# Eight graphs through attention, three graph convolutions and attention again: a third bank for transposed probabilities and another order of work at the seams

## The chip, the cores and the metric

The kernel runs on one Trainium2 chip, on 8 cores, each with eight of the 64 graphs and with all the weights; nothing passes between cores. The metric is the device time of the slowest core in microseconds. On each core TensorE (PE) multiplies and transposes into eight PSUM banks, VectorE (DVE), ScalarE (ACT) and GpSimd (POOL) work element by element, and SyncE (SP) issues nearly all DMAs. Every engine takes its own instructions in order; semaphores order them across engines.

## The reference, cut to what matters

`x` is 64 x 128 x 384, `adj` 64 x 128 x 128. Five layers follow each other, each on `h = relu(layernorm(x))`:

```
x = x + attention(h, adj, adj)            # 12 heads of 32: softmax(q k * scale + 2 adj) v, then Wo, bias
x = x + convolution(h, adj, L1)           # one layer
x = x + convolution twice(h, adj, L2)     # the second on the result of the first
x = x + attention(h, adj)                 # the bias is adj, once

def convolution(h):
    a = softmax(h @ h.T / sqrt(384))
    attn = a * adj / (sum(a * adj) + 1e-10)
    ctx = upper(attn) @ (h @ Wl.T + bl) + diag(attn) * (h @ Ws.T + bs) + lower(attn) @ (h @ Wr.T + br)
    return relu(layernorm(ctx) * gamma + beta)
```

## The kernel before

All is written by hand for each engine, in one order that holds for all cores; the waits are semaphores with constant values. The layers are five passes. A pass of attention handles graphs `a` = 0 to 7 (the last pass 8 to 15), one step each (`attention_step` on every engine); the convolutions are 24 steps `c` (`convolution_step`). fp32 products are made of three products of split operands (`product`, lines 349 to 351): each operand has a rounded high part and a low rest. Weights pass through two raw buffers: a DMA, a rounding (`round_weight`), and the rest (`split_weight`), and the raw buffer is loaded again when the rest is made. `SPLIT_IN_STEP` says in which step a matrix is rounded and split: 4, 5 and 6, those of the first convolution, in steps 5, 6 and 7. In these steps ScalarE rounds them and GpSimd makes the rest.

One step of attention for graph `a`: TensorE transposes the normalised probabilities in three chunks of four heads (`transpose_probs`, line 481), VectorE or ScalarE copies each chunk from its bank to SBUF (`keep_probsT`; `PROBS_BY_VECTOR` lists those of VectorE), TensorE multiplies with the values (`weigh_values`, line 495), ScalarE rounds the heads (`round_headsT`, line 763), VectorE makes their rest (`split_headsT`, line 1151), TensorE projects them in the next step (`project_out`, lines 349 to 351 with `headsT`), VectorE adds the residual (`keep_y`, line 1164), to which GpSimd has added the bias (`add_out_bias`, line 978). For the graphs behind, VectorE inverts the sums of the softmax (`invert_sums`, lines 1137 and 1139), GpSimd multiplies the probabilities (`normalise_probs`, line 985, three operations), TensorE projects the values two graphs ahead (`project_v`) and VectorE keeps them (`keep_v`, line 1110).

Banks: the chunks of transposed probabilities, the values and some others take turns in two banks, 4 and 5 (`PAIR_USES` is the list of uses; a use waits until the use two places before is read: `wait_free`). Scores have banks 0 to 3, heads bank 6, y bank 7. Bank 1 becomes the bank of the right side in the convolution, bank 3 that of the attention matrix u.

At the seam between steps 5 to 7 and the first convolution, further work lies in the same steps: the moments of x for the next layer's h on VectorE (`moments_in_step`, line 1070 on), the deviation on GpSimd (`deviation_in_step`, lines 942 and 948), h on ScalarE (`normalise_of_step`, line 717), the transposes of the first h (`transpose_g`, `keep_gT`, `split_gT`), its product with itself (`gram`, line 612), the exponentials and the attention matrix of graph 0 (`conv_max`, `conv_exponentials`, `attention_rows` with `denom`, line 1279), its transpose and split into triangles (`transpose_attn`, `split_attn`, lines 1260 to 1264), and the projections to the left, right and own side (`project_left`, `project_right`, `project_own`).

## Time and profile before

| | |
|---|---|
| time, median of 3 runs | 365.02 us (364.75 to 365.94) |
| time of the profiled execution | 365.1 us |
| its span, slowest of 8 cores | 363.0 us (the cores: 360.7 to 363.0) |
| TensorE busy | 343.8 us, 95% |
| VectorE busy | 274.2 us, 76% |
| ScalarE busy | 215.5 us, 59% |
| GpSimd busy | 177.4 us, 49% |
| granted TensorE clock | 9 tenths or more in all 40 slices |
| chain of work that ended last | PE 70%, DVE 15%, ACT 10%, issue 3% |

The span is that of the slowest core, from its first to its last instruction; the time has 2.1 us more around it. A row of a timeline has the start, the duration, the engine, the line, the operation with what it writes and reads, and in square brackets how long the engine was idle before it and what ended that. Ends of matmuls are modelled and overlap; the distance between starts is what counts. Names of tiles are without buffer numbers there, so that all eight banks read `bank`; some names cover two tensors in one memory (`odd_high` and `odd_low` are also the transposed h of the convolution, `qT` also its sides).

### The profile page before, as it was taken

To read this page: it belongs to the slowest core of one execution; us is meant where nothing else is said; L and a number is where in the kernel's file an instruction comes from. 1 tells how busy PE (TensorE), PEld (TensorE's weight loads), DVE (VectorE), ACT (ScalarE), POOL (GpSimd) and SP (SyncE) were. 2 spreads that over 40 slices of the span, in tenths; PEclk is the share of its full clock that TensorE was granted. 3 is DMA by queue.
4 is the path that set the end of the run, shared out by engine and by line. 5 is a ranking of instruction groups with operands and counts; after the bars stand their busy time and mean duration, and the time that the engine had idled before them with its cause. 6 is when DMAs were issued, how large, how long until landed. Compare 5 with 4: busy or idle time off the path is not lost.

```text
span 363.0 us, 7698 instructions; the slowest of 8 cores (360.7 to 363.0 us)
## 1 busy us (share of the span) xinstructions
PE 343.8 (95%) x2524; PEld 300.2 (83%) x2524; DVE 274.2 (76%) x1068; ACT 215.5 (59%) x724; POOL 177.4 (49%) x254
## 2 busy tenths in 40 slices
PE   4998999998889999999999999999999999999995
PEld 3887778886678899899989998998988787798784
DVE  4738789996577988777778776787873397899944
ACT  3556887998535255445654522654443478799941
POOL 2144344577963557644554541476521225267580
PEclk9999999999999999999999999999999999999999
DMA  7943500000240038040018022003002000000001
GB/s 192 243 123 85 157 0 3 3 2 2 67 132 0 1 64 79 35 129 4 0 26 149 2 68 64 3 1 108 2 0 67 0 3 1 2 24 24 35 33 67
DMA packets 13079, 18.12 MB, mean 50 GB/s; under 512 B 880, under 2 KB 13040, under 8 KB 13040
## 3 DMA queue, kind: packets, MB, share of 16 engines
q1 hardware_dynamic: 12896, 17.44, 19.8%
q8 instruction: 21, 0.34, 0.4%
q10 hardware_dynamic: 144, 0.20, 0.2%
q14 instruction: 18, 0.15, 0.1%
HBM read 16.06 MB, written 1.57 MB: 49 GB/s over the span
## 4 chain that ended last, share of the span: by engine, by line
PE 70%; DVE 15%; ACT 10%; issue 3%; DMA 1%; POOL 0%; SPq 0%; DVEq 0%
PE bank L349 16%; PE bank L351 15%; PE bank L350 15%; ACT probs L750 6%; PE bank L612 4%; PE bank L627 4%; DVE probs L1121 4%; PE bank L625 4%; ACT probsT L759 2%; PE bank L481 2%; PE bank L463 2%; PE bank L602 2%; DVE row_abs L1131 2%; DMA x<-x_in 1%; PE bank L671 1%
## 5 line engine op out<-in xcount | busy, mean ns | idle before, releaser
L349 PE MATMUL bank<-weights_high,odd_high 128*128 128x384 f32 x240 | 82.7, 344 | 0.0
L351 PE MATMUL bank<-weights_high,odd_low 128*128 128x384 f32 x240 | 80.6, 336 | 0.0
L350 PE MATMUL bank<-weights_low,odd_high 128*128 128x384 f32 x240 | 80.5, 335 | 0.0
L750 ACT ACTIVATE probs<-probs,neg_row_max 128x128 f32<-128x128 f32 x192 | 74.6, 398 | 6.3 <-DVE row_abs L1131 6.3
L985 POOL TENSOR_TENSOR probs<-probs,inv_kept 128x512 f32<-128x512 f32 x48 | 48.6, 1041 | 48.9 <-DVE inv_kept L1139 48.9
L859 ACT ACTIVATE probsT<-bank,o_sum 128x384 f32<-128x384 f32 x24 | 14.0, 583 | 72.1 <-DVE bank L1303 72.1
L1121 DVE CUSTOM_DVE_ANT_0 probs<-adj,bank 128x128 f32<-128x128 f32 x192 | 43.5, 281 | 6.6 <-PE bank L463 6.4
L349 PEld LDWEIGHTS bank<-weights_high,odd_high 128*128 128x128 f32 x240 | 45.2, 188 | 0.2 <-issue 0.2
L350 PEld LDWEIGHTS bank<-weights_low,odd_high 128*128 128x128 f32 x240 | 45.1, 188 | 0.0
L351 PEld LDWEIGHTS bank<-weights_high,odd_low 128*128 128x128 f32 x240 | 45.0, 188 | 0.0
L1008 POOL TENSOR_SCALAR o_var_eps<-o_squares,denom_eps 128x1 f32<-128x1 f32 x24 | 6.3, 265 | 66.4 <-ACT probsT L859 66.4
L750 ACT ACTIVATION_READ_ACCUMULATOR probs<-probs,neg_row_max 128x1 f32 x192 | 37.5, 196 | 0.0
L1131 DVE TENSOR_REDUCE row_abs<-probs 128x4 f32<-128x512 f32 x48 | 32.7, 683 | 1.3
L481 PE MATMUL bank<-consts,probs 128*128 128x128 f32 x192 | 28.0, 280 | 3.8 <-DVE probsT L1147 2.7
L942 POOL TENSOR_TENSOR rstd<-var_eps,minus_half 128x1 f32<-128x1 f32 x32 | 17.6, 549 | 27.0 <-DVE var_eps L1081 25.3
L481 PEld LDWEIGHTS bank<-consts,probs 128*128 128x128 f32 x192 | 20.6, 141 | 9.7 <-issue 8.5
L969 POOL TENSOR_TENSOR weights_low<-weights,weights_high 128x384 fp32r<-128x384 f32 x27 | 27.0, 1015 | 0.0
L1303 DVE SCALAR_TENSOR_TENSOR bank<-own,diag,bank 128x384 f32<-128x384 f32 x24 | 14.9, 623 | 15.1 <-PE bank L627 15.0
L1255 DVE TENSOR_TENSOR qT<-bank,vectors 128x384 f32<-128x384 f32 x48 | 26.3, 548 | 0.1
L759 ACT COPY probsT<-bank 128x512 f32<-128x512 f32 x38 | 21.1, 584 | 8.6 <-PE bank L481 8.6
L717 ACT ACTIVATE hs<-x,shift,rstd 128x384 f32<-128x384 f32 x32 | 22.1, 701 | 6.9 <-POOL shift L948 5.5
L1003 POOL TENSOR_TENSOR odd_low<-qT,odd_high 128x384 fp32r<-128x384 f32 x24 | 24.4, 1017 | 2.5 <-ACT odd_high L847 2.4
(106 smaller groups left out, 816.4 us busy)
## 6 DMA issues: line engine op xcount, KB each, us to landing
weights<-weight SPq DMA_DIRECT2D x17, 576.0 KB, 4.7
vectors<-vector SPq DMA_DIRECT2D x19, 192.0 KB, 7.8
x<-x_in SPq DMA_DIRECT2D x8, 192.0 KB, 7.4
y_out<-x SPq DMA_DIRECT2D x8, 192.0 KB, 1.9
adj<-adj_in SPq DMA_DIRECT2D x2, 256.0 KB, 10.2
consts<-consts_in ACTq DMA_DIRECT2D x1, 192.0 KB, 3.1
```

The lines of the kernel that those rows point to most:

```text
L349: pe.matmul(to, left_high, right_high, start=c == 0, stop=False)
L350: pe.matmul(to, left_high, right_low, start=False, stop=False)
L351: return pe.matmul(to, left_low, right_high, start=False, stop=c == CHUNKS - 1)
L481: mm = pe.transpose(probsT_bank(a, m)[:, g * 128:(g + 1) * 128], probs[:, a % AHEAD, m * PER_CHUNK + g], ident)
L750: ins = act.activation(probs[:, a % AHEAD, h], probs[:, a % AHEAD, h], ACT.Exp, scale=-1.0, bias=neg_row_max[:, a % AHEAD, h:h + 1], accum ...
L759: act.copy(flat(probsT[:, m]), probsT_bank(a, m)[:, :]).then_inc(probsT_kept_act, 1)
L969: ins = pool.tensor_tensor(weights_low[:, s, k], weights[:, i % RAW, k], weights_high[:, s, k].bitcast(F32), ALU.subtract)
L985: pool.tensor_tensor(probs[:, a % AHEAD, at], probs[:, a % AHEAD, at], inv_kept[:, a % AHEAD, at].unsqueeze(2).to_broadcast([128, PER_CHUN ...
L1003: pool.tensor_tensor(flat(gT_low[:, c % PARTS]), flat(gT[:, c % 2]), flat(gT_high[:, c % PARTS]).bitcast(F32), ALU.subtract).then_inc(gT_s ...
L1121: ins = dve.tensor_tensor_reduce(out=probs[:, a % AHEAD, h], in0=adj[:, a % GRAPHS], in1=score_bank[g][:, m * NODES:(m + 1) * NODES], scal ...
L1131: dve.tensor_reduce(row_abs[:, a % AHEAD, at], probs[:, a % AHEAD, at], AX.X, ALU.max, apply_absolute_value=True).then_inc(abs_found, 1)
L1255: dve.tensor_tensor(to[:], from_bank[:, 0:FEATURES], vector(pass_of_conv(c), v), ALU.add).then_inc(kept, 1)
```

## The change

It has four parts.

1. In the last two steps of a pass of attention (graphs 6 and 7, 14 and 15) the third chunk of transposed probabilities no longer takes its turn in banks 4 and 5. It gets a bank of the scores: bank 1 in the first pass, bank 3 in the last. Graph 6 (14) waits only for the scores to be kept, graph 7 (15) for the copy of the third chunk of the graph before; `project_right(0)`, whose bank is bank 1, waits for the last copy. In these two steps ScalarE now copies chunk 0, which VectorE copied.
2. In steps 5 to 7 of both passes VectorE keeps y and splits the heads before all else; the moments and the inversion of the sums follow.
3. Matrices 4, 5 and 6 are split by VectorE; matrix 4 is also rounded by it, in step 5, behind the moments and ahead of the values of graph 7. GpSimd has no weight to split at the seam.
4. The second and third h of the convolution are normalised later: on ScalarE behind the exponentials of the first attention matrix, one before and one after the rounding of matrix 6. Their deviations, and the biases of graphs 5 and 6, come one step later on GpSimd, behind the normalisation of the next graph's probabilities. In convolution step 0 VectorE splits the attention matrix first, then the heads of graph 7, y of graph 6 and the left side.

```
-PROBS_BY_VECTOR = ((5, 1), (6, 0), (6, 2), (7, 0), (7, 2))
+PROBS_BY_VECTOR = ((5, 1), (6, 2), (7, 2))
...
+        def third_apart(t, m):
+            return t >= GRAPHS - VALUES_AHEAD and m == CHUNKS - 1
...
-                steps += [("t", t, m) for m in range(CHUNKS)]
+                steps += [("t", t, m) for m in range(CHUNKS) if not third_apart(t, m)]
...
         def probsT_bank(a, m):
+            if third_apart(a % GRAPHS, m):
+                return score_bank[3] if a >= GRAPHS else score_bank[1]
             return bank_of(a // GRAPHS, "t", a % GRAPHS, m)
...
             def transpose_probs(a, m):
                 pe.wait_ge(probs_ready, CHUNKS * a + m + 1)
-                wait_free(a // GRAPHS, "t", a % GRAPHS, m)
+                if not third_apart(a % GRAPHS, m):
+                    wait_free(a // GRAPHS, "t", a % GRAPHS, m)
+                elif a % GRAPHS == GRAPHS - VALUES_AHEAD:
+                    pe.wait_ge(scores_kept, CHUNKS * GRAPHS * (a // GRAPHS + 1))
+                else:
+                    wait_probsT(a - 1, m)
...
             def project_right(c):
+                if c == 0:
+                    wait_probsT(GRAPHS - 1, CHUNKS - 1)
...
ScalarE, attention_step:
-                keep_probsT(a, 0)
+                if t + VALUES_AHEAD < GRAPHS:
+                    keep_probsT(a, 0)
...
-                    if u in SPLIT_IN_STEP:
-                        round_weight(SPLIT_IN_STEP[u])
                     return
                 round_headsT(a - 1)
                 if t + VALUES_AHEAD < GRAPHS:
                     exponentials(a + 2, 1)
-                keep_probsT(a, 1)
+                else:
+                    keep_probsT(a, 0)
                 if a == GRAPHS - 2:
                     keep_gT(0)
+                keep_probsT(a, 1)
                 keep_probsT(a, 2)
...
                 if u == FIRST_CONV - 1:
-                    round_weight(SPLIT_IN_STEP[u])
                     conv_exponentials(0)
+                    normalise_of_step(u - 2)
                 if FIRST_CONV - VALUES_AHEAD <= u < FIRST_CONV:
-                    normalise_of_step(u - 1)
-                if u == FIRST_CONV - 2:
                     round_weight(SPLIT_IN_STEP[u])
                 if a == LAST:
                     round_last_headsT()
                 elif t + 1 == GRAPHS:
+                    normalise_of_step(u - 1)
                     round_headsT(a)
...
GpSimd, attention_step (and in convolution_step, behind split_gT(1), + deviation_in_step(u - 1)):
-                add_out_bias(a)
-                if GRAPHS - 3 <= u < FIRST_CONV:
-                    split_weight(SPLIT_IN_STEP[u])
-                    deviation_in_step(u)
+                if GRAPHS - 3 < a < GRAPHS:
+                    add_out_bias(a - 1)
+                    deviation_in_step(u - 1)
+                if a != GRAPHS - 3 and a != GRAPHS - 2:
+                    add_out_bias(a)
...
VectorE, attention_step:
-                if a == GRAPHS - 3:
-                    moments_in_step(u - 1)
                 if t > 1:
                     keep_y(a - 2)
-                if t + 1 < GRAPHS and t + AHEAD >= GRAPHS:
-                    invert_sums(a + 1)
-                keep_probsT(a, 0)
                 split_headsT(a - 1)
-                if t + AHEAD < GRAPHS:
+                if a == GRAPHS - 3:
+                    moments_in_step(u - 1)
+                if t + 1 < GRAPHS:
                     invert_sums(a + 1)
...
-                elif t + VALUES_AHEAD < GRAPHS:
+                elif a == GRAPHS - 3:
+                    moments_in_step(u)
+                    round_weight(SPLIT_IN_STEP[u])
+                    split_weight(SPLIT_IN_STEP[u])
+                if GRAPHS - AHEAD <= t < GRAPHS - VALUES_AHEAD:
                     keep_v(a + VALUES_AHEAD)
...
-                if GRAPHS - 3 <= u < FIRST_CONV:
+                if GRAPHS - 2 <= u < FIRST_CONV:
+                    split_weight(SPLIT_IN_STEP[u])
                     moments_in_step(u)
...
VectorE, convolution_step:
+                if c == 0:
+                    split_attn(0)
+                    split_headsT(GRAPHS - 1)
+                    keep_y(GRAPHS - 2)
                 keep_side(c, left, left_bank, BL, left_made, left_kept)
                 if c == 0:
-                    split_attn(0)
```

What VectorE does from the copy of chunk (5,1) to the heads of graph 5, in steps 5 and 6; `values` are those of graph 7, `x<-bank7` is y of graph 4. Before:

```order
L1147 COPY probsT<-bank5 128x512 [waits probsT_made]
L1110 TENSOR_TENSOR values<-bank5,vectors 128x384 [waits v_made]
L1070 BN_STATS stats<-x 128x6 [waits rstd_done,y_kept]
L1055 MEMSET spare 128x1 [waits bn_done]
L1075 BN_AGGR moments<-stats 128x2
L1080 TENSOR_SCALAR neg_mean<-moments 128x1 [waits mv_done]
L1081 TENSOR_SCALAR var_eps<-moments 128x1
L1164 TENSOR_TENSOR x<-bank7,x 128x384 [waits y_made,res_made]
L1137 RECIPROCAL inv_sum<-row_sum 128x12 [waits exp_done]
L1139 SCALAR_TENSOR_TENSOR inv_kept<-row_abs,inv_sum 128x12 [waits sums_inverted]
L1147 COPY probsT<-bank4 128x512 [waits probsT_made]
L1151 TENSOR_TENSOR headsT_low<-bank6,headsT_high 128x384 [waits headsT_rounded]
```

And in the change:

```order
L1163 COPY probsT<-bank5 128x512 [waits probsT_made]
L1086 BN_STATS stats<-x 128x6 [waits rstd_done,y_kept]
L1071 MEMSET spare 128x1 [waits bn_done]
L1091 BN_AGGR moments<-stats 128x2
L1096 TENSOR_SCALAR neg_mean<-moments 128x1 [waits mv_done]
L1097 TENSOR_SCALAR var_eps<-moments 128x1
L1107 CAST weights_high<-weights 128x1152 [waits weight_loaded4]
L1112 TENSOR_TENSOR weights_low<-weights,weights_high 128x1152 [waits weight_rounded4]
L1126 TENSOR_TENSOR values<-bank5,vectors 128x384 [waits v_made]
L1180 TENSOR_TENSOR x<-bank7,x 128x384 [waits y_made,res_made]
L1167 TENSOR_TENSOR headsT_low<-bank6,headsT_high 128x384 [waits headsT_rounded]
```

The moments stand before the values, the cast and the split of matrix 4 are new between them, and the heads come before the inversion and before any copy.

GpSimd from the normalisation of graph 6 on; the `x` rows are the biases, `odd_low` the rest of the first transposed h, `rstd` and `shift` the deviation. Before:

```order
L985 TENSOR_TENSOR probs<-probs,inv_kept 128x512 x2
L978 TENSOR_TENSOR x<-x,vectors 128x384 [waits h_made]
L959 TENSOR_TENSOR weights_low<-weights,weights_high 128x1152 [waits weight_rounded4]
L942 TENSOR_TENSOR rstd<-var_eps,minus_half 128x1 [waits var_done,h_made]
L948 TENSOR_TENSOR shift<-neg_mean,rstd 128x1 [waits pow_done]
L1003 TENSOR_TENSOR odd_low<-qT,odd_high 128x384 [waits gT_rounded]
L985 TENSOR_TENSOR probs<-probs,inv_kept 128x512 [waits sums_guarded]
```

And in the change:

```order
L999 TENSOR_TENSOR probs<-probs,inv_kept 128x512 x2
L1018 TENSOR_TENSOR odd_low<-qT,odd_high 128x384 [waits gT_rounded]
L999 TENSOR_TENSOR probs<-probs,inv_kept 128x512 [waits sums_guarded]
L999 TENSOR_TENSOR probs<-probs,inv_kept 128x512 x2
L992 TENSOR_TENSOR x<-x,vectors 128x384 [waits h_made]
L956 TENSOR_TENSOR rstd<-var_eps,minus_half 128x1 [waits var_done,h_made]
```

Between the normalisations of graphs 6 and 7 there is now only the rest of the first h; the bias of graph 5 and the deviation have moved behind that of graph 7.

TensorE's three chunks of graphs 14 and 15 in the last pass, without the repeated rows between; the bank stands in the name. Before:

```order
L481 MATMUL bank5<-consts,probs 128x128 [waits probsT_kept_act,probs_ready]
L481 MATMUL bank4<-consts,probs 128x128 [waits v_kept,probs_ready]
L481 MATMUL bank5<-consts,probs 128x128 [waits probsT_kept_dve,probs_ready]
L481 MATMUL bank4<-consts,probs 128x128 [waits probsT_kept_act,probs_ready]
L481 MATMUL bank5<-consts,probs 128x128 [waits probsT_kept_dve,probs_ready]
L481 MATMUL bank4<-consts,probs 128x128 [waits probsT_kept_dve,probs_ready]
```

And in the change:

```order
L492 MATMUL bank5<-consts,probs 128x128 [waits probsT_kept_act,probs_ready]
L492 MATMUL bank4<-consts,probs 128x128 [waits v_kept,probs_ready]
L492 MATMUL bank3<-consts,probs 128x128 [waits scores_kept,probs_ready]
L492 MATMUL bank5<-consts,probs 128x128 [waits probsT_kept_act,probs_ready]
L492 MATMUL bank4<-consts,probs 128x128 [waits probsT_kept_act,probs_ready]
L492 MATMUL bank3<-consts,probs 128x128 [waits probsT_kept_dve,probs_ready]
```

The third chunk of graph 14 no longer waits for a copy of the same step, and that of graph 15 waits for one of the step before. The first pass has the same with bank 1.

## Rows read from the trace of the kernel before

**Rows 1.** Windows: length, then busy us of PE, PEld, DVE, ACT, POOL, clock.

```profile
80.00:110.00 30.00, 25.59 (x232) 21.50 (x231) 19.68 (x64) 18.18 (x54) 23.83 (x25) 1.00 0.21 61
120.00:280.00 160.00, 159.99 (x914) 146.05 (x914) 123.41 (x409) 76.14 (x215) 79.45 (x138) 1.00 0.22 43
340.00:360.00 20.00, 18.15 (x185) 14.87 (x183) 11.82 (x37) 10.11 (x41) 11.18 (x12) 1.00 0.12 41
```

**Rows 2.** Timeline of PE in the first seam: start, duration, instruction, [idle before].

```profile
85.18 0.41 PE L349 MATMUL bank<-weights_high,headsT_high 128*128 128x384 f32 x1 [1.40 <-DVE headsT_low L1151]
...
86.83 0.35 PE L349 MATMUL bank<-weights_high,odd_high 128*128 128x384 f32 x1
...
92.08 0.63 PE L481 MATMUL bank<-consts,probs 128*128 128x128 f32 x4 [1.36 <-DVE probsT L1147]
92.54 0.41 PE L349 MATMUL bank<-weights_high,headsT_high 128*128 128x384 f32 x1
...
99.66 0.41 PE L349 MATMUL bank<-weights_high,headsT_high 128*128 128x384 f32 x1
...
104.54 0.42 PE L349 MATMUL bank<-weights_high,odd_high 128*128 128x384 f32 x1
...
107.42 0.91 PE L612 MATMUL bank<-qT 128*128 128x128 f32 x6 [1.07 <-DVE attn_rightT L1264]
```

**Rows 3.** Timeline of ACT in step 5.

```profile
82.90 0.48 ACT L763 CAST headsT_high<-bank 128x384 fp32r<-128x384 f32 x1
```

**Rows 4.** Timeline of DVE in steps 5 and 6.

```profile
82.74 0.55 DVE L1070 BATCH_NORM_STATS2 stats<-x 128x6 f32<-128x384 f32 x1
...
83.67 0.55 DVE L1164 TENSOR_TENSOR x<-bank,x 128x384 f32<-128x384 f32 x1
84.14 0.22 DVE L1137 RECIPROCAL inv_sum<-row_sum 128x12 f32<-128x12 f32 x1
84.39 0.17 DVE L1139 SCALAR_TENSOR_TENSOR inv_kept<-row_abs,inv_sum 128x12 f32<-128x12 f32 x1
84.48 0.55 DVE L1151 TENSOR_TENSOR headsT_low<-bank,headsT_high 128x384 fp32r<-128x384 f32 x1
...
91.26 0.68 DVE L1147 COPY probsT<-bank 128x512 f32<-128x512 f32 x1
```

**Rows 5.** Timeline of DVE at the start: rounding and splitting a matrix.

```profile
9.90 0.76 DVE L1091 CAST weights_high<-weights 128x1152 fp32r<-128x1152 f32 x1 [0.80 <-DMA weights<-weight]
10.70 1.36 DVE L1096 TENSOR_TENSOR weights_low<-weights,weights_high 128x1152 fp32r<-128x1152 f32 x1
```

**Rows 6.** Timeline of POOL in the first seam and in a late convolution.

```profile
83.90 0.55 POOL L942 TENSOR_TENSOR rstd<-var_eps,minus_half 128x1 f32<-128x1 f32 x1 [2.01 <-DVE var_eps L1081]
...
84.67 3.04 POOL L985 TENSOR_TENSOR probs<-probs,inv_kept 128x512 f32<-128x512 f32 x3
87.66 1.01 POOL L978 TENSOR_TENSOR x<-x,vectors 128x384 f32<-128x384 f32 x1
...
101.46 2.66 POOL L959 TENSOR_TENSOR weights_low<-weights,weights_high 128x1152 fp32r<-128x1152 f32 x1
...
243.51 2.95 POOL L969 TENSOR_TENSOR weights_low<-weights,weights_high 128x384 fp32r<-128x384 f32 x3
```

**Rows 7.** Timeline of DVE beside those two POOL rows.

```profile
101.84 2.29 DVE L1279 SCALAR_TENSOR_TENSOR denom<-e_sum,e_adj_sum 128x1 f32<-128x1 f32 x1
...
244.58 0.94 DVE L1285 SCALAR_TENSOR_TENSOR denom_eps<-denom 128x1 f32<-128x1 f32 x1
```

**Rows 8.** Timeline of PE in the last three steps of the last pass.

```profile
344.56 0.42 PE L349 MATMUL bank<-weights_high,headsT_high 128*128 128x384 f32 x1 [0.46 <-DVE headsT_low L1151]
...
350.22 0.63 PE L481 MATMUL bank<-consts,probs 128*128 128x128 f32 x4 [0.44 <-DVE probsT L1147]
350.68 0.41 PE L349 MATMUL bank<-weights_high,headsT_high 128*128 128x384 f32 x1
...
355.21 0.41 PE L349 MATMUL bank<-weights_high,headsT_high 128*128 128x384 f32 x1
```

More of the change, by code:

```diff
@@ L700, in _ @@
             transpose_attn(0)
-            wait_probsT(GRAPHS - 1, CHUNKS - 2)
-            wait_probsT(GRAPHS - 1, CHUNKS - 1)
+            wait_probsT(GRAPHS - 1, 0)
+            wait_probsT(GRAPHS - 1, 1)
             for c in range(CONVS):
@@ L1017, in convolution_step @@
                     split_gT(1)
+                    deviation_in_step(u - 1)
                 if c + 2 < CONVS:
@@ L1221, in attention_step @@
                     return
+                if t > 1:
+                    keep_y(a - 2)
+                split_headsT(a - 1)
                 if a == GRAPHS - 3:
                     moments_in_step(u - 1)
-                if t > 1:
-                    keep_y(a - 2)
-                if t + 1 < GRAPHS and t + AHEAD >= GRAPHS:
-                    invert_sums(a + 1)
-                keep_probsT(a, 0)
-                split_headsT(a - 1)
-                if t + AHEAD < GRAPHS:
+                if t + 1 < GRAPHS:
                     invert_sums(a + 1)
@@ L1407, in _ @@
                 attention_step(a, a)
-            split_headsT(GRAPHS - 1)
-            keep_y(GRAPHS - 2)
             for c in range(CONVS):
```

## The prediction, made before the change was run

> **What bounds the kernel now.** I read the windows first, then TensorE's timeline in the two seams that the change touches, with what ended each of its waits, then the other engines' timelines there. In the convolutions TensorE is busy 159.99 of 160 us; in the seam from 80 to 110 us it is busy 25.59 of 30, and from 340 to 360 us 18.15 of 20 [rows 1]. So a microsecond taken out of a seam leaves the whole time, as nothing between has slack. What holds TensorE in the first seam is VectorE, as the brackets say: 1.40 us for split heads, 1.36 for a copied chunk of transposed probabilities (a bank to be freed), 1.07 for the attention matrix [rows 2]. The longest work of GpSimd there is a weight split of 2.66 us [rows 6].
>
> I call the steps of graphs 5, 6, 7 of the first pass steps 5 to 7 (13 to 15 in the last pass). "Heads", "values", "y" are `split_headsT`, `keep_v`, `keep_y`; "A for B" gives a start as I work it out and the start before; those of TensorE before are in [rows 2].
>
> **The change part by part, first seam.** I carry the starts forward; each addition is a duration or a distance from a row.
>
> Step 5: heads of graph 4 no longer stand behind the moments and the inversion. ScalarE rounds them by 82.90 + 0.48 = 83.38 [rows 3]; VectorE's split (0.55) starts about 83.4 and TensorE 0.15 after its end, as now (84.48 + 0.55 against 85.18, 0.70 from start to start) [rows 2, 4]: 84.1 for 85.18. Next on TensorE is a product into the bank whose chunk (5,1) VectorE copies. VectorE now does moments (82.74 to 83.67: 0.93) and inversion (84.14 to 84.48: 0.34) ahead of that copy [rows 4]: 83.4 + 0.47 + 0.93 + 0.34 = 85.15, copy 0.68, release 0.15, so the product starts at 86.0 for 86.83. Gain 0.85; the copy is what is late next.
>
> GpSimd's deviation starts 0.23 after those moments (83.67 against 83.90) [rows 4, 6], so at 83.4 + 0.47 + 0.93 + 0.23 = 85.05 for 83.90, and normalising graph 6 (three operations, 3.04) starts at 85.8 for 84.67 and delivers by 86.8, 87.8, 88.8 if alone.
>
> Step 6, the new cost: VectorE now rounds matrix 4 (0.76) and splits it (1.36) [rows 5] ahead of the values of graph 7, while GpSimd normalises. The moments of the next graph end at 85.15 + 0.61 + 0.93 = 86.7. What happens when both want SBUF is in the trace: of the small VectorE operations with two SBUF operands (`inv_kept`, alone, takes 0.17 [rows 4]), `denom` took 2.29 under GpSimd's split and ended at 104.13, it at 104.12; one issued at 244.58 between GpSimd's back-to-back operations (x3 from 243.51) ended at 245.52, about the end of the second [rows 6, 7]. So VectorE waits for the running GpSimd operation and slips in before the next. I let the wide operations do the same, and GpSimd wait for VectorE in turn. Cast 86.84 to 87.5, GpSimd's second operation to 88.5, split 88.5 to 89.7, third operation to 90.7; values at 89.6, released at 90.3. TensorE transposes chunk (6,1) at 90.3 and (6,2), whose own bank needs no copy now, at 90.8 to 91.3. Heads of graph 5 are split at 90.55 and done in time. The next output product starts at 91.3 for 92.54: gain 1.2. Removed here: the 1.4 wait for the copy; paid: about 1 us for the values.
>
> The Trainium skill (page "SBUF — State Buffer", section "Who interferes with whom") says that the second of the two to issue is blocked for the other's whole instruction, that a VectorE cast in its two-port mode contends too, and so speaks against moving this work to VectorE. The trace agrees for two-operand operations by the 2.29. Without the hold on the cast the values would come 0.65 us earlier and the sum move by 0.15, as GpSimd's chain below takes over.
>
> No row shows GpSimd held by VectorE: 0 to 1.3 us (one split) each time. I take the full hold, as the operation is the same pair in the other order, and keep 0 for the range.
>
> Step 7: GpSimd now splits g (start 91.0, after ScalarE's rounding), which holds VectorE's inversion for graph 7 to 92.0; normalising runs from 92.15, with VectorE's split of matrix 5 let in after the first operation (93.2 to 94.4): 95.2 + 1.2 = 96.4. The bias of graph 5 (1.01), at 87.66 before [rows 6], now comes after this: 97.4. `keep_y(5)` waits for it, and the heads of graph 6 stand behind it on VectorE: split from 97.96, TensorE's product at 97.96 + 0.70 = 98.7 for 99.66. Gain 1.0. The transposes are through at 98.0, so the moved bias takes back 0.7 of what the free bank gave.
>
> Convolution 0: TensorE has the same products as before up to project_own, which starts 104.54 - 99.66 = 4.88 after that product [rows 2]: 103.6. The split of the third matrix (GpSimd 2.66 before, VectorE 1.36 now) ends at 103.1, so it isn't waited for; `denom` now waits for a bias of 1 us, not for a split of 2.66. VectorE reaches the attention matrix at 104.0, before project_own ends at 105.3, since the heads and two other operations now stand behind it: the wait of 1.07 [rows 2] goes. gram(1) starts at 105.3 for 107.42: **gain 2.1**. The second and third h (normalised later, at 100.6 and 102.3) are needed at 103.1 and 105.9; they cost nothing, covered by step 7's products. Without that cover TensorE would wait for ScalarE there. Matrix 4 is split by 89.7, where GpSimd did it behind its bias, by 87.66 + 1.01 + 2.66 = 91.3 [rows 6], and matrix 5 earlier too, so SP's loads behind them start no later.
>
> **Last pass.** Only the bank, the order of heads and the chunk copies change. Heads of graph 12 are bounded by ScalarE: 0.2 of the 0.46 idle goes. The two waits for a copied chunk go (0.44 at 350.22, as much in the last step); with the overlap of the next issue each is worth 0.5. GpSimd's normalising begins 0.6 later, still 0.4 ahead of the chunk that needs it. Output products: 350.0 for 350.68, then 354.0 for 355.21 [rows 8]; the last keeps its distance: **gain 1.2**.
>
> Sum: 2.1 + 1.2 = 3.3. The profiled execution took 365.1 us, 2.1 of it outside its span of 363.0, and is 0.1 above the median of 365.02: 365.1 - 3.3 = **361.8 us**.
>
> **Rivals.**
> 1. *One GpSimd operation later.* The cast reaches the end of GpSimd's first operation with 0.14 us to spare (86.70 against 86.84). If `inv_kept` at 85.07 must wait for the deviation (85.05 to 85.60), all on VectorE is 0.4 later, the cast waits for the second operation, the values come at 91.3. Carried on, gram(1) starts at 105.7: gain 1.7 + 1.2, 362.2 us. Against it: under the same deviation (83.90 to 84.45) `inv_kept` took 0.17 [rows 4, 6], though only 0.06 of it was left. The Trainium skill's rule on that page (a GpSimd operation that reads SBUF holds the pair) gives this rival. Chance 0.22.
> 2. *GpSimd isn't held.* Then normalising graph 7 ends 1.2 earlier, and keep_y and heads with it: gain 2.7 + 1.2, 361.2 us; with VectorE not held either 3.4 + 1.2, 360.5. The 2.29 speaks against the latter. Chance 0.10.
> 3. *VectorE gets in only when GpSimd's queue is empty.* The cast waits till 88.86, the split of matrix 5 till 97.4; heads of graph 6 follow at 100.0 and the product at 100.7, later than before by 1.0; 1.1 comes back at the attention matrix: gain 0.1 + 1.2, 363.8 us. Against: the one of 244.58 got in between two of three [rows 6, 7]. Chance 0.14.
> 4. *The first seam's gain is given back in the convolution*, as left and right are kept two operations (0.9) later on VectorE. They have 1.3 us before the mix. 1.2 is left: 363.9 us. Chance 0.07.
> 5. *Slower.* Rival 3, and the two splits on VectorE's chain also run at GpSimd's pace while both are at SBUF (2.66 for 1.36, 1.3 each): 363.8 + 2.6 = 366.4 us. It decides once a split under a normalisation takes over 2.5 us and the output product of graph 6 starts after about 103. For: VectorE has 4.8 us more work in the seam (0.76 + 3 x 1.36), in front of what TensorE waits for. Against: held operations ended 0.02 after GpSimd's end [rows 6, 7], with no slow tail. Chance 0.05.
>
> **Numbers.** The forecast has 0.42. The range takes in the bounds of the unknown holds and rival 3, 360.5 to 363.8, and leaves out rivals 4 and 5 (0.12). A measurement here tells 0.3%, 1.1 us, from no change. The forecast, rivals 1 and 2, and about 0.11 of rivals 3 and 4, whose gains of 1.2 to 1.3 lie at that bound, are faster: 0.85; 0.10 within; 0.05 slower.
>
> **What the changed profile would show.** Right: no wait of TensorE for `attn_rightT` before gram(1), and none for a VectorE copy at the third chunk in either pass; output products near 91.3 and 98.7; VectorE's cast and splits ending at ends of GpSimd's operations; GpSimd's normalising longer than 3.04; a wait of TensorE at `headsT_low` of graph 6 whose cause is the bias of graph 5. Wrong: a wait of over 1.5 us at chunk (6,1) for the values, a split over 2.5 us, or gram(1) later than 106.5; and, on the other side, a cast of 0.76 beside an undisturbed normalisation of 3.04.

## The result, and the profile after

The changed kernel takes 361.27 us (median of 4 runs, 361.11 to 361.98) beside 365.25 for the kernel before (4 runs, 364.75 to 365.94): ratio 0.990, 95% interval 0.9882 to 0.9918, so 3.0 to 4.3 us less. Forecast: 361.8. The profiled execution took 361.11 us with a span of 359.0 on core 4, its slowest (the cores: 357.6 to 359.0). Some executions run with a lower granted clock on one die and take longer (382.85 us in `e3_splits_gpsimd`, 390.23 in `e9_fourth_on_gpsimd`, 380.32 in `e10_bias_mid_shift8`); all times and ratios here and below leave them out.

The cores don't reach the changed code at the same time, so the two profiles are best compared from a place up to which both programs are alike: the twelve transposes of graph 5 (at 81.73 on core 7 before, 80.94 on core 4 after; add 0.79 to a start after to read it on the clock of the rows above). The windows answer to [rows 1]:

```profile
core 4: us, PE busy (x) PEld busy (x) DVE busy (x) ACT busy (x) POOL busy (x), PEclk, DMA share, GB/s
80.00:110.00 30.00, 28.20 (x248) 23.61 (x247) 24.16 (x75) 18.12 (x54) 18.59 (x22) 1.00 0.19 61
120.00:280.00 160.00, 159.49 (x905) 144.53 (x905) 122.18 (x398) 74.68 (x209) 78.24 (x137) 1.00 0.17 45
```

TensorE is busy 28.20 of 30 us in the first seam (25.59 before), but in the convolutions it is idle for 0.5 us (0.01 before). TensorE's timeline in the seam, for [rows 2]:

```profile
83.33 0.42 PE L355 MATMUL bank<-weights_high,headsT_high 128*128 128x384 f32 x1 [0.35 <-DVE headsT_low L1167]
85.14 0.45 PE L355 MATMUL bank<-weights_high,odd_high 128*128 128x384 f32 x1
88.09 0.60 PE L492 MATMUL bank<-consts,probs 128*128 128x128 f32 x4
89.42 1.06 PE L492 MATMUL bank<-consts,probs 128*128 128x128 f32 x8 [0.72 <-DVE values L1126]
90.35 0.41 PE L355 MATMUL bank<-weights_high,headsT_high 128*128 128x384 f32 x1
97.59 0.42 PE L355 MATMUL bank<-weights_high,headsT_high 128*128 128x384 f32 x1 [0.58 <-DVE headsT_low L1167]
104.12 0.83 PE L623 MATMUL bank<-qT 128*128 128x128 f32 x6
```

Three waits are left: 0.35 for the heads of graph 4 in step 5 (1.40 before), 0.72 for the values of graph 7 in step 6, and 0.58 for the heads of graph 6 in step 7. The waits for copied chunks are gone, and so is the one for the attention matrix ahead of gram(1) (104.12). VectorE beside it, for [rows 4]:

```profile
84.30 0.19 DVE L1155 SCALAR_TENSOR_TENSOR inv_kept<-row_abs,inv_sum 128x12 f32<-128x12 f32 x1
...
85.94 0.76 DVE L1107 CAST weights_high<-weights 128x1152 fp32r<-128x1152 f32 x1
86.73 2.08 DVE L1112 TENSOR_TENSOR weights_low<-weights,weights_high 128x1152 fp32r<-128x1152 f32 x1
88.73 0.55 DVE L1126 TENSOR_TENSOR values<-bank,vectors 128x384 f32<-128x384 f32 x1
...
90.37 0.83 DVE L1155 SCALAR_TENSOR_TENSOR inv_kept<-row_abs,inv_sum 128x12 f32<-128x12 f32 x1
...
91.76 1.77 DVE L1112 TENSOR_TENSOR weights_low<-weights,weights_high 128x1152 fp32r<-128x1152 f32 x1
...
96.42 0.56 DVE L1180 TENSOR_TENSOR x<-bank,x 128x384 f32<-128x384 f32 x1 [1.95 <-POOL x L992]
```

And GpSimd, for [rows 6], each operation of normalising graph 6 by itself, then graph 7 and the bias of graph 5:

```profile
84.27 0.55 POOL L956 TENSOR_TENSOR rstd<-var_eps,minus_half 128x1 f32<-128x1 f32 x1 [3.19 <-DVE var_eps L1097]
...
85.04 1.04 POOL L999 TENSOR_TENSOR probs<-probs,inv_kept 128x512 f32<-128x512 f32 x1
86.04 1.55 POOL L999 TENSOR_TENSOR probs<-probs,inv_kept 128x512 f32<-128x512 f32 x1
87.56 2.15 POOL L999 TENSOR_TENSOR probs<-probs,inv_kept 128x512 f32<-128x512 f32 x1
90.16 1.01 POOL L1018 TENSOR_TENSOR odd_low<-qT,odd_high 128x384 fp32r<-128x384 f32 x1 [0.46 <-ACT odd_high L861]
91.28 4.15 POOL L999 TENSOR_TENSOR probs<-probs,inv_kept 128x512 f32<-128x512 f32 x3
95.39 0.99 POOL L992 TENSOR_TENSOR x<-x,vectors 128x384 f32<-128x384 f32 x1
```

The two engines take turns, operation by operation. The cast begins at 85.94, 0.10 ahead of GpSimd's second operation, and runs in its own 0.76; GpSimd's operation takes 1.55 instead of 1.04. The split is issued while that one runs and takes 2.08 (1.36 alone); the third operation, issued under the split, takes 2.15. The bias ends at 96.38, `keep_y(5)` starts at 96.42, then the heads, then the product at 97.59: the chain that the prediction named. The end of the last pass, for [rows 8] (the transposes of graph 13 stand 2.59 us earlier than before, so add 2.59):

```profile
341.86 0.42 PE L355 MATMUL bank<-weights_high,headsT_high 128*128 128x384 f32 x1 [0.35 <-DVE headsT_low L1167]
...
347.33 0.41 PE L355 MATMUL bank<-weights_high,headsT_high 128*128 128x384 f32 x1
...
351.23 0.41 PE L355 MATMUL bank<-weights_high,headsT_high 128*128 128x384 f32 x1
...
354.20 0.42 PE L355 MATMUL bank<-weights_high,headsT_high 128*128 128x384 f32 x1 [0.36 <-DVE headsT_low L1173]
```

**Where the time went, on every core.** From TensorE's timelines of all eight cores, the median distance between four landmarks (transposes of graph 5, first mix, transposes of graph 13, last matmul), and from the first of them to the second gram. The mix is the product of the attention matrix's triangles with the left and right sides. The expectations below count the two transposes one graph lower, as graphs 4 and 12; the instructions are the same. The cores of one kernel agree within about 0.1 us, but for `e3_splits_gpsimd` below.

| kernel | to gram(1) | graph 5 to first mix | to graph 13 | to last matmul | the three |
|---|---|---|---|---|---|
| before | 25.70 | 28.35 | 231.98 | 17.62 | 277.95 |
| after | 23.17 | 25.75 | 232.77 | 16.22 | 274.74 |

So the changed code saves 3.21 us: 2.60 in the first seam, 1.40 in the last pass, and **0.79 is lost again in the convolutions**. The measured 3.98 has 0.8 more; in the two profiles that stands ahead of the first landmark. In the profile before, the slowest core reached it at 81.73 and the other seven at 79.39 to 80.58; after, all lie between 79.56 and 80.94. The difference arises in the first 20 us, where the programs are the same: the last 61.9 us up to the landmark take the same on all sixteen. Over 18 later runs of the kernel before, the median core's span is 361.65 us, over the 4 of the changed one 358.20: 3.45 less.

The 0.79 falls in one place, the step of the second convolution pass whose rows of before are in [rows 6, 7] (GpSimd's three splits at 243.51). VectorE there after, and TensorE:

```profile
239.49 0.63 DVE L1343 SCALAR_TENSOR_TENSOR bank<-bank,o_rstd,vectors 128x384 f32<-128x384 f32 x1 [0.46 <-POOL o_rstd L1026]
...
241.17 0.99 DVE L1297 SCALAR_TENSOR_TENSOR denom<-e_sum,e_adj_sum 128x1 f32<-128x1 f32 x1
242.19 0.92 DVE L1303 SCALAR_TENSOR_TENSOR denom_eps<-denom 128x1 f32<-128x1 f32 x1
```

```profile
243.64 0.91 PE L638 MATMUL bank<-qT,attn_rightT 128*128 128x384 f32 x2 [0.49 <-DVE qT L1273]
```

Before, the first of these stood idle 0.21, not 0.46. Being 0.25 late, `denom` is issued just behind the start of GpSimd's second split and waits for its end (0.99; before 0.26); then `denom_eps` waits for the third, as it waited for the second before. The side behind them comes late, and TensorE stands 0.49. The 0.49 and a slower start behind it (243.64 comes 0.65 late, the matmuls that follow 0.76) make the loss, on all eight cores. GpSimd and ScalarE had kept their distances up to there, but for one GpSimd operation that began 0.3 us late near 217 us, which cost nothing.

### The profile page after: what moved, and what is told of

Read it like the earlier page. It is cut to its first block, busy times and chain, and to the rows that moved or that the text cites. A ratio compares the mean times of both kernels' runs of the same rounds, so it can differ in the third digit from the quotient of the medians.

```text
span 359.0 us, 7698 instructions; the slowest of 8 cores (357.6 to 359.0 us)
## 1 busy us (share of the span) xinstructions
PE 343.1 (96%) x2524; PEld 299.7 (83%) x2524; DVE 276.3 (77%) x1068; ACT 216.3 (60%) x727; POOL 172.4 (48%) x251
## 4 chain that ended last, share of the span: by engine, by line
PE 70%; ACT 14%; DVE 10%; POOL 2%; issue 2%; DMA 1%; SPq 0%; DVEq 0%; POOLq 0%
PE bank L355 16%; PE bank L357 15%; PE bank L356 15%; ACT probs L764 8%; PE bank L638 4%; PE bank L623 4%; PE bank L636 4%; ACT probsT L773 3%; DVE probs L1137 3%; PE bank L492 2%; PE bank L613 2%; PE bank L469 2%; PE bank L506 1%; DVE row_abs L1147 1%; DMA x<-x_in 1%
## 5 line engine op out<-in xcount | busy, mean ns | idle before, releaser
L999 POOL TENSOR_TENSOR probs<-probs,inv_kept 128x512 f32<-128x512 f32 x48 | 51.3, 1098 | 49.8 <-DVE inv_kept L1155 49.7
L773 ACT COPY probsT<-bank 128x512 f32<-128x512 f32 x42 | 23.2, 584 | 6.9 <-PE bank L492 6.7
```

The source lines that it names most:

```text
L773: act.copy(flat(probsT[:, m]), probsT_bank(a, m)[:, :]).then_inc(probsT_kept_act, 1)
L999: pool.tensor_tensor(probs[:, a % AHEAD, at], probs[:, a % AHEAD, at], inv_kept[:, a % AHEAD, at].unsqueeze(2).to_broadcast([128, PER_CHUN ...
```

## Experiments

### The two passes apart

`e1_late_only` is the kernel before with the last pass alone changed; `e2_first_only` the changed kernel with the last pass as before. In both, which chunk VectorE copies and which stands apart goes by the pass. Beside the changed kernel, the line that chooses the chunk reads in the first (that line alone):

```diff
-        def third_apart(t, m):
-            return t >= GRAPHS - VALUES_AHEAD and m == CHUNKS - 1
+        def third_apart(late, t, m):
+            return late and t >= GRAPHS - VALUES_AHEAD and m == CHUNKS - 1
```

(`not late and ...` in the second. The first also has heads ahead of the inversion in the last pass, and one chunk copy there back on ScalarE.) Expected of the first:

> The kernel before with the last pass alone changed (third chunk apart, heads ahead of the inversion, one chunk copy of graphs 14 and 15 back on ScalarE). Theory: the last pass gives 1.4 us by itself (the chain from the transposes of graph 12 to the last matmul takes 16.2 us for 17.6), the first seam nothing, and the convolutions take what they took before (232.0 us from the first mix to the transposes of graph 12), as no engine's program ahead of them has another length. So about 363.8 us beside 365.2, ratio 0.996. Rival A, that all of the 3.98 us belongs to the two seams and the convolutions lose nothing of their own: 1.4 here too, but the first pass alone then gives 2.6. Rival B, that only the two chunk waits count: 0.9, ratio 0.9975.

Expected of the second:

> The changed kernel with the last pass as it was before. Theory: the first seam gives 2.55 us up to the first mix (25.75 us from the transposes of graph 4 for 28.35), and the convolutions give 0.75 of it back (232.75 us for 232.0), by one late VectorE instruction near the 19th convolution: 1.8 us, about 363.4 beside 365.2, ratio 0.995. The two parts then add up to 3.2; the rest of the 3.98 would be cores that began later in the runs before. Rival A: the convolutions lose nothing, 2.6 us, ratio 0.993, and the two parts add up to 4.0.

Measured: 362.99 us and 362.59 beside 364.62; ratios 0.9958 (0.9944 to 0.9972) and 0.9941 (0.9928 to 0.9953).

| kernel | to gram(1) | graph 5 to first mix | to graph 13 | to last matmul | the three |
|---|---|---|---|---|---|
| e1 | 25.70 | 28.35 | 231.99 | 16.22 | 276.56 |
| e2 | 23.16 | 25.74 | 232.77 | 17.62 | 276.13 |

The parts don't touch each other: 1.39 and 1.82 add up to the 3.21. The loss in the convolutions comes with the first pass's part. Rival A fell in both (the convolutions do lose), and rival B of the first too (1.39, not 0.9); by the time of the slowest core the two ratios multiply to 0.990, which can't tell 3.2 from 4.0, the landmarks can.

### Which moved part carries the first seam

`e3_splits_gpsimd` gives the splits of matrices 4 to 6 back to GpSimd and the cast to ScalarE (VectorE's and GpSimd's part alone):

```diff
 elif a == GRAPHS - 3:
     moments_in_step(u)
-    round_weight(SPLIT_IN_STEP[u])
-    split_weight(SPLIT_IN_STEP[u])
...
 if GRAPHS - 2 <= u < FIRST_CONV:
-    split_weight(SPLIT_IN_STEP[u])
     moments_in_step(u)
...
 if a != GRAPHS - 3 and a != GRAPHS - 2:
     add_out_bias(a)
+if GRAPHS - 3 <= u < FIRST_CONV:
+    split_weight(SPLIT_IN_STEP[u])
```

> The changed kernel with the matrices 4 to 6 split by GpSimd again (at the end of its steps 5 to 7) and matrix 4 rounded by ScalarE. Theory: VectorE's splits held GpSimd by 1.6 and 1.1 us but took 8 us of splits from it. With them back the values of graph 7 come 2 us earlier and TensorE doesn't wait for them (0.7), normalising is 3.04 again, but the split of matrix 6 now stands behind two biases and a deviation on GpSimd and ends near 104.8, where project_own began at 102.5: TensorE waits for weights_low about 2 us there, and loses 1.5 to 2 in all, about 363 us, ratio to the kernel before 0.994. Rival: the holds cost as much as the splits, so this is as fast as the changed kernel or faster, 360.5 to 361.3.

Measured: 364.11 us, ratio 0.9989 (0.9978 to 0.9999). Nearly all is lost: 29.87 us to the first mix (25.75 after). GpSimd's normalising of graph 6, TensorE's wait, and the windows behind it:

```profile
84.54 3.04 POOL L1001 TENSOR_TENSOR probs<-probs,inv_kept 128x512 f32<-128x512 f32 x3
...
104.52 0.41 PE L355 MATMUL bank<-weights_high,odd_high 128*128 128x384 f32 x1 [2.45 <-POOL weights_low L975]
```

```profile
104.00:105.00 1.00, 0.48 (x3) 0.51 (x4) 0.73 (x2) 0.00 (x0) 1.00 (x2) 1.00 0.00 0
105.00:106.00 1.00, 1.00 (x6) 1.00 (x5) 0.00 (x0) 0.00 (x0) 0.92 (x3) 0.69 0.45 106
106.00:108.00 2.00, 2.00 (x10) 2.00 (x9) 0.00 (x0) 0.00 (x0) 0.01 (x1) 0.50 0.68 250
108.00:109.00 1.00, 1.00 (x7) 1.00 (x6) 0.29 (x1) 0.04 (x1) 0.00 (x0) 0.60 0.00 0
```

The wait is the expected one. Not expected was the clock: with this wait the granted clock falls to 0.50 (1.2 of 2.4 GHz) for some 3 us, on seven of the eight cores. Core 6, with the same wait, kept 1.00 and took 28.32 to the first mix: the splits cost 2.57 there, and the clock the other 1.5 on the rest. Normalising graph 6 takes 3.04 again, with none of VectorE's splits beside it, and the wait for the values is gone. So the rival fell; of the three splits, the last one above all must not be on GpSimd. The convolutions take 232.00 here.

`e4_attn_behind` makes the attention matrix of convolution 0 where it was made before:

```diff
-                if c == 0:
-                    split_attn(0)
-                    split_headsT(GRAPHS - 1)
-                    keep_y(GRAPHS - 2)
                 keep_side(c, left, left_bank, BL, left_made, left_kept)
                 if c == 0:
+                    split_attn(0)
```

(the heads and y go back ahead of the loop.)

> The changed kernel with the attention matrix of convolution 0 made where it was before, behind the heads of graph 7, y of graph 6 and the left side. Theory: VectorE can't split those heads before 102.8, so the matrix comes about 1.3 us later and TensorE waits for it ahead of the second gram again, about 1.0 us: 362.3 us, ratio to the kernel before 0.992. Rival: the wait is gone anyway, since the heads come earlier in the changed seam: 361.3 us, and no wait of TensorE for attn_rightT.

Measured: 362.20 us, ratio 0.9949 (0.9931 to 0.9967); 26.79 to the first mix, 1.04 more than after, with the wait back:

```profile
103.94 0.91 PE L623 MATMUL bank<-qT 128*128 128x128 f32 x6 [0.80 <-DVE attn_rightT L1282]
```

So the attention matrix's place is worth 1.0 of the seam's 2.6.

`e11_orders_alone` keeps all orders, but the third chunk of the first pass goes to the pair of banks again (`return late and t >= ...`, as in the diff above).

> The changed kernel whose third chunk in the first pass goes to the pair of banks again, as before, with all the new orders kept (in the last pass it stays apart). Theory: in the first seam the own bank is worth little by itself, as TensorE's next waits stand right behind it: in step 6 the values of graph 7 hold the second and the third chunk until 89.4 anyway, in step 7 the output product waits 0.58 us for heads. So 23.2 to 23.5 us from the transposes of graph 4 to the second gram for 23.17, and at most 0.3 us more than the changed kernel: 361.3 to 361.6. Rival: each of the two third chunks waits for the copy of the first one again, 0.5 us each as in the last pass: 24.2 and 362.3 us.

Measured: 361.34 us, ratio 0.9891 (0.9869 to 0.9912); 23.19 to gram(1) and 25.76 to the first mix: no difference. One wait for a copy comes back and is paid out of the one behind it, as the product of graph 6 starts when heads let it:

```profile
95.99 0.63 PE L492 MATMUL bank<-consts,probs 128*128 128x128 f32 x4 [0.33 <-ACT probsT L771]
```

In the first pass the own bank, after which the change is named, is worth nothing beside these orders; in the last pass 1.3 of the 1.4 us come at the two places where TensorE waited for a copy (what the bank alone would give there wasn't tried).

### What the convolutions lost

`e5_shift_dve` and `e6_shift_pool` only make the program of one engine longer ahead of everything else:

```diff
+            for k in range(16):
+                dve.memset(pad[:, k:k + 1], 0.0)
             for b in range(GROUP):
                 moments_of(b, b)
```

(three memsets at the start of GpSimd's program in the other.)

> The changed kernel with 16 tiny memsets of an unused tile at the start of VectorE's program, where it waits for the first x; nothing else. Theory: the 0.77 us that the convolutions lose near the 19th step (232.77 us from the first mix to the transposes of graph 12, for 231.98) hang on where in VectorE's program the instruction stands that begins 0.25 us late there: it scales the output of the step before, and in the kernel before and in the one with VectorE's splits back on GpSimd it isn't late. With the program 16 instructions longer ahead of it, the late start moves to another instruction, where it most likely hides: 232.0 us, and 0.8 us less than the changed kernel in all, about 360.5 us. Rival: the late start comes from the timing of GpSimd against VectorE in that step, whatever the program's length: 232.77 again, no change, 361.3 us.

> The changed kernel with 3 tiny memsets at the start of GpSimd's program (it has three splits fewer than before). Theory: of the two late starts that the changed kernel has in the convolutions, GpSimd's 0.3 us near 216 us moves or goes, which costs nothing now either; VectorE's near 238 us stays, so 232.77 us from the first mix to the transposes of graph 12 and 361.3 us, no change. Rival: the late start of VectorE follows from that of GpSimd; then both go, 232.0 us and about 360.5 us in all.

Measured: 360.86 us (ratio 0.9891, 0.9878 to 0.9905) and 361.11 (0.9906, 0.9893 to 0.9919). The times alone can't tell, the landmarks do: 232.4 and 232.8 from the first mix to graph 13. VectorE in that step with 16 memsets, core 4:

```profile
238.57 0.62 DVE L1344 SCALAR_TENSOR_TENSOR bank<-bank,o_rstd,vectors 128x384 f32<-128x384 f32 x1 [0.21 <-POOL o_rstd L1027]
240.25 0.26 DVE L1298 SCALAR_TENSOR_TENSOR denom<-e_sum,e_adj_sum 128x1 f32<-128x1 f32 x1
240.55 0.94 DVE L1304 SCALAR_TENSOR_TENSOR denom_eps<-denom 128x1 f32<-128x1 f32 x1
```

The late start and the 0.99 are gone, though nothing near that step was changed. In their place an instruction of the last pass's start is 0.36 late (286.34) and TensorE waits there:

```profile
289.33 0.44 PE L356 MATMUL bank<-weights_high,hT_high 128*128 128x384 f32 x1 [0.44 <-DVE values L1127]
```

So the memsets of `e5_shift_dve` gave back half of the loss and not all, as its expectation had it. GpSimd's three memsets removed its own late start near 217 us and left VectorE's 0.46, so the one doesn't follow from the other; both expectations' rivals fell. The late start hangs on the position in the engine's program. Counted along VectorE's instructions (core 4 of each profile), the one that begins late stands two places later in the changed kernel than before. It is 0.25 to 0.27 late in all six kernels that have it in that place (the changed one, e2, e4, e6, e7, e11), and on time in the other seven: two places earlier in the kernel before, e1 and e9, three in e8, four in e3, and 8 and 16 places later in e10 and e5. The trace has a transfer of instructions on queue 14 some 0.6 us behind each such start (at 240.1 behind 239.49 after; at 287.0 behind 286.34 here, while the one at 240.1 moved to 232.7), so that a block of code is late is likely, but only argued. The Trainium skill (page "Runtime: NRT & Kernel Launch", section "Instruction fetch mechanics") calls the cost of crossing such a block mostly hidden. The changed kernel's trace agrees as far as TensorE goes: of six transfers on that queue between 120 and 280 us on core 4, five have no wait of it behind them, and behind the one at 240.1 it stood 0.49.

### Better versions

`e7_bias_mid` adds the bias of graph 5 between the second and third chunk of normalising graph 7:

```diff
                 for m in range(CHUNKS):
+                    if a == GRAPHS - 1 and m == 2:
+                        add_out_bias(a - 2)
```

> The changed kernel with the bias of graph 5 added by GpSimd between the second and the third chunk of normalising graph 7, not behind the third. Theory: TensorE's wait of 0.58 us at the output product of graph 6 comes from that bias by way of y of graph 5 and the heads on VectorE. It now ends about 1.0 us earlier, the third chunk 1.0 later, just as TensorE comes to transpose it: the wait goes or falls to 0.1, so 0.5 us less in the first seam (22.7 us from the transposes of graph 4 to the second gram, for 23.17), about 360.8 us. Rival: the third chunk is late instead, by up to 0.5: no change.

Measured: 360.88 us, ratio 0.9898 (0.9884 to 0.9912); 22.77 to gram(1), 0.40 less, and the wait of 0.58 is gone. As expected.

`e8_mixed` is that, with matrices 4 and 5 split by GpSimd and 6 by VectorE; `e9_fourth_on_gpsimd` gives 5 to VectorE too, behind the heads of graph 6.

> The changed kernel with matrices 4 and 5 split by GpSimd (matrix 4 rounded by ScalarE), matrix 6 split by VectorE, and the bias of graph 5 between the chunks as in the run before this one. Theory: of the three splits only that of matrix 6 comes too late on GpSimd (project_own waited 2.45 us for it when all were there, and the clock fell to 0.50 behind that wait); that of matrix 4 on VectorE delays the values of graph 7, which costs 0.72 us. So both waits go and the one of 0.58 falls: 22.3 us from the transposes of graph 4 to the second gram for 23.17, and 232.0 or 232.8 from the first mix to the transposes of graph 12: 359.6 to 360.4 us. Rival: GpSimd's split of matrix 5, behind its bias and deviation, delays the bias of graph 6 and with it the heads of graph 7, or matrix 5 itself comes late for project_right: no faster than the changed kernel, 361.3 us or more.

> The run with the splits mixed, with matrix 5 on VectorE too, right behind the heads of graph 6; only matrix 4 is split by GpSimd. Theory: there TensorE stood 0.85 us at project_right of convolution 0, as GpSimd's split of matrix 5 ended at 99.2 where the product could have begun at 98.5. On VectorE it is done by about 97.5, GpSimd's biases and deviations come 2.6 us earlier, so the 0.85 goes: 22.2 us from the transposes of graph 4 to the second gram, for 23.02 there and 23.17 in the changed kernel, and 24.8 to the first mix for 25.75: about 360.0 us. Rival: the split delays the copy of chunk (7,2), the denominators and the attention matrix on VectorE, and TensorE waits for attn_rightT instead: 23 us to the second gram, 361 us.

Measured: 361.01 us (0.9895, 0.9876 to 0.9914) with 23.02 to gram(1), and 360.37 (0.9864, 0.9841 to 0.9887) with 22.97. Both sums were too good, by 0.7 and 0.8. In the first, the rival's mechanism held: TensorE stood 0.85 us until GpSimd's split of matrix 5 had ended at 96.58 + 2.66 = 99.24:

```profile
96.58 2.66 POOL L975 TENSOR_TENSOR weights_low<-weights,weights_high 128x1152 fp32r<-128x1152 f32 x1
...
99.34 0.41 PE L355 MATMUL bank<-weights_high,odd_high 128*128 128x384 f32 x1 [0.85 <-issue]
```

In the second that wait moved on, to the split of matrix 6; its rival had the 23 us to gram(1), but by a wait for the attention matrix, which didn't come:

```profile
95.93 0.66 PE L492 MATMUL bank<-consts,probs 128*128 128x128 f32 x4 [0.38 <-POOL probs L1003]
102.04 0.41 PE L355 MATMUL bank<-weights_high,odd_high 128*128 128x384 f32 x1 [0.57 <-DVE weights_low L1119]
```

In both the values' wait of 0.72 was gone, and other engines' work stood right behind it.

`e10_bias_mid_shift8` is `e7_bias_mid` with 8 memsets at the start of VectorE's program.

> The changed kernel with the bias of graph 5 between the chunks and 8 tiny memsets at the start of VectorE's program. Theory: the bias gives 0.4 us in the first seam (22.77 to the second gram, as without the memsets), and the shift moves the late instruction of the 19th convolution: 232.0 to 232.4 us from the first mix to the transposes of graph 12 for 232.78, depending on what it falls on now (16 memsets gave 232.38, with a new wait of 0.4 for values at the start of the last pass). So about 360.2 us. Rival: with another length ahead of it the late start lands on an instruction that TensorE waits for by as much: 232.8 and 360.8 us.

Measured: 360.51 us, ratio 0.9869 (0.9845 to 0.9894). The landmarks are as expected, and the rival fell.

| kernel | to gram(1) | graph 5 to first mix | to graph 13 | to last matmul | the three |
|---|---|---|---|---|---|
| e7 | 22.77 | 25.34 | 232.78 | 16.22 | 274.34 |
| e9 | 22.97 | 25.55 | 231.97 | 16.21 | 273.73 |
| e10 | 22.75 | 25.33 | 231.99 | 16.22 | 273.54 |

The last is the shortest by its landmarks, 4.41 us below before and 1.20 below the changed kernel; its interval still overlaps with that of the changed kernel.

## Why the prediction was right, and where it wasn't

On the clock of the rows before (after plus 0.79):

1. **Step 5** held: product at 84.12 (forecast 84.1), the next one at 85.93 (86.0). `inv_kept` took 0.19 under the deviation (its row is at 84.27 above), so rival 1 fell.
2. **Step 6** held within 0.2: chunk (6,1) at 90.21 (90.3), product at 91.14 (91.3). The cast, foreseen at 86.84 behind GpSimd's first operation, began at 86.73, 0.14 ahead of that one's end in the trace, and took its 0.76 all the same; GpSimd's second operation was held as foreseen, and the split ended at 89.60 for 89.7.
3. **GpSimd held by VectorE**, for which no row stood, was taken in full and measured in full: 4.67 for 3.04 in graph 6, 4.15 for 3.04 in graph 7. Run e3, where only GpSimd splits, has 3.04. This settles rivals 2 and 3, and 5 with them (no split took over 2.5 us). The Trainium skill's rule (page "SBUF — State Buffer", section "Who interferes with whom") is that the second to issue is blocked for the other's whole instruction, and that a cast in its two-port mode contends too. The trace agrees for the wide operations, the cast's 0.76 against GpSimd's 1.55 among them. It differs at the place of rival 1, which that rule gave: `inv_kept` takes 0.83 behind the rest of the first h, but 0.19 under the deviation. One sign didn't show as the prediction gave it: the splits ended inside GpSimd's next operation, not at ends of its operations.
4. **Step 7**: mechanism right (normalising, bias, y, heads, product), 98.38 for 98.7. The moved bias costs what e7 gives back, 0.40; the prediction had it at 0.7.
5. **Convolution 0**: project_own at 103.27 (103.6), no wait for the attention matrix, gram(1) at 104.91 (105.3). The seam's term was 2.1 and measured 2.5 to gram(1), 2.6 to the mix: sized too small by 0.4 in steps 6 and 7. Run e4 prices the attention matrix at 1.04, for 1.1 in the prediction.
6. **Last pass**: products at 344.45, 349.92 and 353.82 against graph 13; forecast for the last two were 350.0 and 354.0. The term was 1.2 and measured 1.40: the two chunk waits gave 0.65 each, not 0.5, and the heads 0.1, not 0.2.
7. **The step that failed** is the first one: "a microsecond taken out of a seam leaves the whole time, as nothing between has slack". Slack was not the point. The stretch between, untouched by the change, took 0.79 us longer, as an instruction in it had moved two places along VectorE's program (the runs of "What the convolutions lost"). Rival 4 had a loss in the convolution at 0.07, but by the left and right sides of its first step, where none occurred.
8. **The sum** of 3.3 is near the 3.21 of the code by luck: the two seams were sized 0.7 too small and the loss of 0.79 was not seen. The median is 0.5 under the forecast; the profiled pair differs by 0.8 ahead of the first landmark, where no part of the change reaches. Why cores differ there stays open.
9. **A wrong cause**: the prediction put step 6's gain down to the free bank ("the 1.4 wait for the copy"). Run e11 shows that the orders alone give it (25.76 to the first mix without that bank, 25.75 with it).

## What to carry to other kernels

Compare two versions between landmarks that both programs have, on every core: the time of the slowest core mixes the change with which core was late at the start, and a stretch that the change doesn't touch may have moved. Where waits stand in a row, undo the parts one by one; a part is worth what the wait behind it leaves, which for the bank in the first pass was nothing. When work moves between two engines that hold each other, ask which piece is due late (here the split of matrix 6), not how long the pieces are.

## What the runs showed of the hardware

- VectorE and GpSimd blocked each other for whole operations in both directions, however small the one that waits: `denom`, 128x1, took 0.99 us for 0.26 behind a GpSimd split, and GpSimd's normalisation 2.15 for 1.04 behind a VectorE split. The deviation of 128x1 on GpSimd (0.55 us) held nothing: `inv_kept`, begun 0.03 behind it, took 0.19.
- A position in an engine's program cost 0.25 to 0.36 us, and by way of such holds 0.79 us of TensorE's time; 3, 8 or 16 one-element-wide memsets far ahead moved it.
- With one wait of 2.45 us TensorE's granted clock fell to 0.50 for about 3 us on seven of eight cores, and stayed at 1.00 on the eighth with a wait of 2.47; on the seven it cost 1.4 to 1.6 us to the first mix beside the eighth.
